# Statistics inside the first stage's updates, and maxima over two banks from a ring of seven

## The chip, the cores and the metric

The kernel runs on one core of a Trainium2 chip. The time is that of one execution on the device, in microseconds (us). TensorE (PE), VectorE (DVE), ScalarE (ACT) and GpSimd (POOL) each work through their own list of instructions, in order; semaphores tie the lists together. SyncE (SP) issues most DMAs.

## What is computed

The reference is a stack of four residual steps on `x` of 2048 tokens by 256 columns, each with a layer norm ahead of it: a projection with a gathered, scanned context; a linear layer with a router over 8 low-rank experts; self-attention with 16 heads of 16 columns over 2048 own keys and 1601 context keys; and a sorted mixture of 8 experts with top 2.

```
x = x + tanh(g_xattn[0]) * (rmsnorm(ln(x)) @ W_in.T + b_in + depool[plug])
x = x + tanh(g_ffn[0])   * (h @ base_w.T + base_b + 2 * (gates x lora)(h))      # h = ln(x)
q, k, v = split(ln(x) @ w_qkv.T); k, v = concat(context, own)
a = softmax(q @ k.T / 4) @ v                                                  # 2048 x 3649, 16 heads
x = x + tanh(g_xattn[1]) * (a @ w_proj.T + b_proj)
x = x + tanh(g_ffn[1])   * moe(ln(x))
```

## The kernel before, in words

Tokens lie in 16 tiles of 128 rows, and the first stages go over these.

Stage a projects the tokens (`project`), adds the result to X (`add_projected`, VectorE, one instruction of 256 columns a tile) and signals `updated["a"]`. When all 16 are added, VectorE adds the gathered context rows to tiles 0 to 3 and takes their mean and variance (`gathered_part`, `first_stats`: add, bn_stats, bn_aggr), then splits the transposed context keys (CP), then does the same with tiles 4 to 7. GpSimd adds the gathered rows of tiles 8 to 15 and signals `part_added`. The context rows and their bias come already multiplied by the gate.

Stage b and c run as one list of steps `s`, in which TensorE projects, turns the gated product `m64` and multiplies it with the experts' weights, while VectorE works on logits, gates and statistics of other tiles.

The attention is the long part. Its unit is a block: one group of 4 heads and 512 queries; there are 4 x 4 = 16 blocks. A block goes over 29 tiles of 128 keys (the last has 65). For each key tile `kt` TensorE makes, in the order that is written out by hand in its list:

- four products for maxima (`maxima`, L1373): queries as weights, 512 keys as the moving side, for the block after, some 7 key tiles ahead. VectorE takes the largest of 512 with one `reduce_max` each (L1074) into `mp`. A span of 65 keys left over is done for four query tiles in one bank (L1370, L1072).
- four products for scores (`scores`, L1398), one a head, 128 keys by 512 queries, with the negated maxima as added rows of the weights. ScalarE takes the exponential (L704) into PX, which has three buffers.
- the weighing (`weigh`, L1411) of the key tile before: eight instructions, four heads side by side, into `pv_ps`.

Heads (and halves) with s = 0 and s = 1 lie in different row groups of the array, so that two products next to each other in the order, one of each, can run at the same time.

The products take their place in PSUM so: maxima and the two kinds of transposes go round four banks (`ring`, `wait_ring`), scores round three (`score_slot`), `pv_ps` has one. A product waits until the bank's last user has been read: `mx_red` counts VectorE's maxima, `exp_done` ScalarE's exponentials. From tile 4 of the last block scores go round all seven.

At `kt == 2` the output of the block before, evacuated into oT, is transposed (`turn_out`) and taken out (`take_out`, L690), and normalised on VectorE at `kt == 5`. At `kt == 22` VectorE reduces `mp` to the block's maxima and splits them (`negated_maxima`), at `kt == 24` TensorE turns them (`turn_maxima`, L1382), ScalarE keeps them (`keep_turned`) and a DMA puts them beside the next queries. Before block 0, 36 key tiles' worth of maxima are taken with nothing beside them.

After attention come the output projection and the experts, which the change doesn't touch.

Of the kernel before, what the change touches and what calls it, by code (L numbers as in the profile page):

```python
# [44 lines left out]
E, RK, FF = 8, 64, 1024  # L45
NF = FF // P
# [26 lines left out]
def build(nc, a, out):  # L73
# [14 lines left out]
    with ctx:  # L88
# [7 lines left out]
        sc_ps = [ctx.enter_context(nc.psum_tensor(f"sc_ps{i}", [P, 512], F32)) for i in range(SB)]  # L96
        pv_ps = ctx.enter_context(nc.psum_tensor("pv_ps", [P, 512], F32))
        mx_ps = [ctx.enter_context(nc.psum_tensor(f"mx_ps{i}", [P, 2, 512], F32)) for i in range(2)]
# [53 lines left out]
        part_added = sem("part_added")  # L152
# [131 lines left out]

        def first_m(kt):

            return 4 * kt + kt % 2 * (kt < KT)

        def m_op(i, kt, k):

            n = 4 * LEAD + first_m(kt) + k
            return i + 1 + n // OPS, n % OPS

        def m_count(kt):
            return first_m(kt + 1) - first_m(kt)
# [4 lines left out]
        ring = []  # L300
        for i in range(-2, BLOCKS):
            for kt in range(NEGATE if i == -2 else 0, KT):
                for k in range(m_count(kt)):
                    ahead, n = m_op(i, kt, k)
                    if 0 <= ahead < BLOCKS:
                        ring.append(("m", ahead, n))
                    if k == 0 and kt == 2 and i >= 1:
                        ring.append(("out", i - 1, 0))
                if kt == TURN and 0 <= i + 1 < BLOCKS:
                    ring.append(("turn", i + 1, 0))  # L310
        ring.append(("out", BLOCKS - 1, 0))
        place = {slot: n for n, slot in enumerate(ring)}
        M_BANKS = [mx_ps[0][:, 0, :], mx_ps[0][:, 1, :], mx_ps[1][:, 0, :], mx_ps[1][:, 1, :]]

        def ring_bank(slot):
            return M_BANKS[place[slot] % 4]

        def wait_ring(pe, slot):

            at = place[slot] - 4  # L320
            if at < 0:
                return
            kind, i, n = ring[at]
            if kind == "m":
                pe.wait_ge(mx_red, i * OPS + n + 1)
# [5 lines left out]
        S_OPS = BLOCKS * KT * G  # L331
        S_WIDER = ((BLOCKS - 1) * KT + 4) * G
        S_BANKS = [*M_BANKS, *(b[:, :] for b in sc_ps)]

        def score_slot(n):
            return (n - S_WIDER) % len(S_BANKS) if n >= S_WIDER else 4 + n % SB

        score_bank, score_after, held = {}, {}, {}
        for n in range(S_OPS):
            slot = score_slot(n)  # L340
            score_bank[n] = S_BANKS[slot]
# [1272 lines left out]
```

## Time and profile before

| | |
|---|---|
| runs shown | 1650.52, 1652.58, 1659.85 us; median 1652.58 |
| profiled execution | 1655.11 us, span 1653.2 us |
| busy in the span | PE 94%, DVE 82%, ACT 68%, POOL 9% |
| chain that ended last | PE 75%, DVE 14%, ACT 7% |
| granted TensorE clock | 0.949 on average |

The span is the time between the first and the last instruction of the profile; the execution's own time is 1.9 us longer. Busy shares are averages over stages with different limits, so stages have to be read apart. The end of a matmul is modelled, and two at a time overlap, so a busy PE isn't one at its peak.

### The profile page before, as it was taken

How to read it: one execution, taken by the hardware profiler on the slowest of the kernel's cores; microseconds unless marked ns; L12 is line 12 of the kernel's file. 1: busy time of each engine (PE TensorE's matmuls, PEld its weight loads, DVE VectorE, ACT ScalarE, POOL GpSimd, SP SyncE). 2: the span in 40 equal slices, each digit the busy share in tenths (PEclk: the TensorE clock that was granted, in tenths of full speed). 3: DMA queues.
4: the chain of work that ended last, by engine and by line, in shares of the span. 5: the costliest groups of instructions: out<-in, count | busy, mean ns of one | idle time of the engine just before them, and what ended most of it. 6: DMA issues, size and time to landing. Idle time of an engine off the chain costs nothing.

```text
span 1653.2 us, 27352 instructions
## 1 busy us (share of the span) xinstructions
PE 1553.8 (94%) x10267; PEld 779.9 (47%) x10267; DVE 1362.8 (82%) x2669; ACT 1117.5 (68%) x2203; POOL 148.1 (9%) x182
## 2 busy tenths in 40 slices
PE   4799999999999999999999999999999999878993
PEld 3679544444444444444444444444444443247882
DVE  6776898999999999999999999999999993133554
ACT  3344004878888888888888888888888888954431
POOL 0500440000000000000000000000000000005652
PEclk9879656999999999999999999999999999999997
DMA  6423403000000110000003000000610000002225
GB/s 191 145 64 122 141 1 82 1 11 1 11 11 1 40 40 11 1 11 1 11 2 79 11 1 11 1 11 1 135 30 11 1 1 2 1 26 90 84 75 181
DMA packets 51753, 68.17 MB, mean 41 GB/s; under 512 B 21207, under 2 KB 32478, under 8 KB 51614
## 3 DMA queue, kind: packets, MB, share of 16 engines
q1 hardware_dynamic: 44444, 53.06, 11.1%
q0 software_dynamic: 5536, 12.35, 2.4%
q8 instruction: 82, 1.34, 0.4%
q10 hardware_dynamic: 1642, 1.01, 0.3%
q14 instruction: 49, 0.40, 0.1%
HBM read 43.26 MB, written 22.87 MB: 40 GB/s over the span
## 4 chain that ended last, share of the span: by engine, by line
PE 75%; DVE 14%; ACT 7%; issue 2%; DMA 1%; POOL 0%; SPq 0%; ACTq 0%; DVEq 0%; POOLq 0%
PE pv_ps L1411 25%; PE sc_ps L1398 18%; PE mx_ps L1373 16%; DVE mp L1074 8%; PE mx_ps L1222 7%; ACT PX L704 6%; PE sc_ps L1222 4%; PE pv_ps L1222 1%; PE mx_ps L1370 1%; PE mx_ps L1382 1%; PE sc_ps L1497 1%; PE mx_ps L1420 1%; PE sc_ps L1248 0%; PE mx_ps L1398 0%; DVE X L1209 0%
## 5 line engine op out<-in xcount | busy, mean ns | idle before, releaser
L1074 DVE TENSOR_REDUCE mp<-mx_ps 128x1 f32<-128x512 f32 x1792 | 1105.7, 681 | 51.9 <-PE mx_ps L1373 46.5
L704 ACT ACTIVATE PX<-sc_ps 128x512 f32<-128x512 f32 x1798 | 931.8, 604 | 217.8 <-PE sc_ps L1398 217.0
L1398 PE MATMUL sc_ps<-QS,KB 50*128 50x512 f32 x1798 | 590.0, 435 | 3.6 <-ACT PX L704 1.2
L1373 PE MATMUL mx_ps<-KB,QS 48*128 48x512 f32 x1792 | 572.7, 476 | 11.6 <-ACT raw L690 7.6
L1411 PE MATMUL pv_ps<-PX,Vg 128*32 128x512 f32 (+1 forms) x3712 | 499.0, 607 | 6.6 <-ACT PX L704 6.5
L1398 PEld LDWEIGHTS sc_ps<-QS,KB 50*128 50x128 f32 x1798 | 274.3, 184 | 289.9 <-ACT PX L704 273.2
L1373 PEld LDWEIGHTS mx_ps<-KB,QS 48*128 48x128 f32 x1792 | 278.5, 193 | 264.0 <-DVE mp L1074 197.5
L1411 PEld LDWEIGHTS pv_ps<-PX,Vg 128*32 128x32 f32 (+1 forms) x3712 | 75.7, 108 | 144.5 <-issue 98.6
L532 POOL COPY Vg<-V 128x256 f32<-128x256 f32 (+1 forms) x32 | 11.7, 377 | 934.9 <-PE pv_ps L1411 934.9
L741 ACT ACTIVATE GE<-mx_ps 128x1024 f32<-128x1024 f32 x39 | 37.9, 1024 | 46.1 <-PE mx_ps L1222 46.1
L552 POOL DMA_INDIRECT XG<-xn_d,slot_tok x39 | 38.0, 974 | 333.8 <-DMA xn_d<-xn 322.2
L676 ACT ACTIVATE mrow<-mx_ps 8x512 f32<-8x512 f32 x16 | 9.4, 586 | 80.1 <-PE mx_ps L1382 78.8
L1370 PEld LDWEIGHTS mx_ps<-KB,QS 48*128 48x128 f32 x256 | 35.5, 199 | 32.9 <-DVE mp L1074 30.0
L558 POOL DMA_INDIRECT y_d<-YS,slot_row x39 | 42.4, 1087 | 43.4 <-DVE YS L1187 37.3
L1105 DVE RECIPROCAL rcp<-raw 128x16 f32<-128x16 f32 x16 | 3.9, 243 | 51.1 <-ACT raw L690 51.1
L1370 PE MATMUL mx_ps<-KB,QS 48*128 48x66 f32 x256 | 39.8, 283 | 1.4 <-DVE mp L1074 0.6
L1222 PE MATMUL mx_ps<-UT,W 64*128 64x128 f32 x624 | 40.2, 278 | 0.0
L1222 PEld LDWEIGHTS mx_ps<-UT,W 64*128 64x128 f32 x624 | 36.4, 188 | 6.2 <-DVE UT L1170 5.3
L1222 PE MATMUL sc_ps<-GE,W 128*64 128x128 f32 x624 | 38.5, 276 | 0.0
L1170 DVE COPY UT<-sc_ps 128x256 f32<-128x256 f32 (+1 forms) x20 | 8.4, 418 | 34.2 <-PE sc_ps L1222 34.2
L734 ACT ACTIVATE XT<-sc_ps 128x512 f32<-128x512 f32 (+1 forms) x20 | 11.7, 587 | 34.7 <-PE sc_ps L1497 34.7
L1222 PEld LDWEIGHTS sc_ps<-GE,W 128*64 128x64 f32 x624 | 33.6, 137 | 2.6 <-issue 0.3
(215 smaller groups left out, 995.4 us busy)
## 6 DMA issues: line engine op xcount, KB each, us to landing
KB<-k_parts SPq DMA_DIRECT2D x56, 128.0 KB, 2.9
k_parts<-PB SPq DMA_DIRECT2D x8, 512.0 KB, 4.3
q_parts<-PB SPq DMA_DIRECT2D x8, 512.0 KB, 5.2
QS<-q_parts SPq DMA_DIRECT2D x32, 128.0 KB, 2.5
KB<-k_parts SPq DMA_DIRECT2D x56, 64.0 KB, 3.2
k_parts<-CP SPq DMA_DIRECT2D x2, 1664.0 KB, 8.5
X<-in_x SPq DMA_DIRECT2D x1, 2048.0 KB, 14.6
QS<-q_parts SPq DMA_DIRECT2D x32, 64.0 KB, 2.3
```

The source lines that it names most:

```text
L552: pool.indirect_dma_start(out=XG[j % XR][:, :], out_offset=None, in_=xn_d[:, :], in_offset=bass.IndirectOffsetOnAxis(ap=slot_tok[:, j:j + ...
L558: pool.indirect_dma_start(out=y_d[:, :], out_offset=bass.IndirectOffsetOnAxis(ap=slot_row[:, j:j + 1], axis=0), in_=YS[j % YR // 2][:, j % ...
L704: act.activation(PX[(KT * i + kt) % PR][0:r, h, :], score_bank[n][0:r, :], ACT.Exp, scale=D ** -0.5).then_inc(exp_done, 1)
L741: act.activation(GE[j % 4][:, :, :], mx_ps[j % 2][:, :, :], ACT.Gelu).then_inc(gelu_done, 1)
L1074: v.reduce_max(mp[:, 4 * t + q, c:c + 1], bank, AX).then_inc(mx_red, 1)
L1222: return pe.matmul(o, l, r, start=start, stop=stop)
L1370: ins = pe.matmul(bank[:, 66 * tt:66 * tt + 66], QS[qb][row, j, tt * P:(tt + 1) * P].bitcast(F32R), KB[g % 2][row, j, c * CH:KCOLS].bitcas ...
L1373: ins = pe.matmul(bank, QS[qb][row, j, t * P:(t + 1) * P].bitcast(F32R), KB[g % 2][row, j, c * CH:c * CH + CH].bitcast(F32R), start=True, ...
L1382: ins = pe.matmul(ring_bank(slot)[0:2 * MR * PAIRS, t * P:(t + 1) * P], mst[:, t, :, :, :].rearrange("p s r j -> p (s r j)"), ident, start ...
L1398: pe.matmul(score_bank[n][0:r, :], KB[g % 2][row, j, kt * P:kt * P + r].bitcast(F32R), QS[qb][row, j, :].bitcast(F32R), start=True, stop=T ...
L1411: ins = pe.matmul(pv_ps[32 * h:32 * h + 32, :], Vg[0:r, kt, h, :], PX[(KT * i + kt) % PR][0:r, h, :], start=kt == 0, stop=kt == KT - 1)
L1420: ins = pe.transpose(ring_bank(slot)[:, t * P:(t + 1) * P], oT[:, t * P:(t + 1) * P], ident)
```

## The change

In the front, the gathered part of all 16 tiles is added on VectorE, multiplied by the gate in the same instruction (so the multiplications of g_ini and b_in by the gate go, and GpSimd's eight adds). The statistics of tiles 0 to 3 stand between the additions of stage a: after tile 9 those of tile 0, after 11, 13 and 15 the next. Eight products into an unused bank (WARM_B) stand ahead of the first turned m64.

In attention, the seven banks become one tensor `ring_ps` and are handed out by a plan: each product takes the bank whose last use is oldest, and two maxima that are reduced together take two banks that lie side by side. Each product waits for that bank's last user, be it a maximum, an exponential, an output or a turned maximum. VectorE takes the maxima of two banks in one instruction of 1024 elements (`paired_maxima`): in an even tile two pairs; in an odd tile one single, one pair, one single. Even and odd are counted over all blocks (i * KT + kt). The score of the fourth head of an even tile moves behind that tile's weighing. The transposes of output and maxima move behind the weighing, and those of the maxima become `transpose`, four instructions in place of eight. ScalarE's copies of them move to where TensorE now makes them.

The core of the diff:

```diff
+        def plan_maxima(i, kt, *ks):
+            ahead = m_op(i, kt, ks[0])[0]
+            if not 0 <= ahead < BLOCKS:
+                return
+            at = len(set(red_at.values())) + 1
+            banks = [oldest[0]]
+            if len(ks) == 2:
+                low = min(range(RB - 1), key=lambda b: max(oldest.index(b), oldest.index(b + 1)))
+                banks = [low, low + 1]
+            for k, bank in zip(ks, banks):
+                n = m_op(i, kt, k)[1]
+                take(("m", ahead, n), bank)
...
         for i in range(-2, BLOCKS):
             for kt in range(NEGATE if i == -2 else 0, KT):
+                if i < 0:
+                    plan_maxima(i, kt, 0, 1)
+                    plan_maxima(i, kt, 2, 3)
+                elif (i * KT + kt) % 2 == 0:
+                    plan_maxima(i, kt, 0, 1)
+                    plan_scores(i, kt, 0, 1)
+                    plan_maxima(i, kt, 2, 3)
+                    plan_scores(i, kt, 2)
+                else:
+                    plan_maxima(i, kt, 0)
+                    plan_scores(i, kt - 1, 3)
+                    plan_scores(i, kt, 0, 1)
+                    plan_maxima(i, kt, 2, 3)
+                    plan_maxima(i, kt, 1)
+                    plan_scores(i, kt, 2, 3)
...
-            pool.wait_ge(updated["a"], NT)
-            for t in range(8, NT):
-                pool.wait_ge(gathered[t], 16)
-                pool.tensor_tensor(out=X[:, t, :], in0=GB[:, t, :], in1=X[:, t, :], op=ALU.add).then_inc(part_added, 1)
...
-            for t in range(4):
-                n = first_stats(t)
+            for t in range(4, NT):
+                add_projected(t)
+                if t >= 9 and t % 2:
+                    v.wait_ge(updated["a"], (t - 9) // 2 + 1)
+                    n = first_stats((t - 9) // 2)
             after(n)
             begin_newton(0)
+            v.wait_ge(updated["a"], NT)
...
                 root_step(2)
+                if new < NT:
+                    n_part = gathered_part(new)
                 root_step(3)
...
+            def paired_maxima(i, n):
+                c, t, j = SPANS[n // 2]
+                v.wait_ge(mx_mm, mm_at[i, n + 1])
+                both = both_banks(i, n)
...
+                    v.reduce_max(mp[:, 4 * t:4 * t + 4, c].rearrange("p (s j) -> p j s", s=2)[:, j], both, AX).then_inc(mx_red, 1)
...
+                if m == 0:
+                    for k in range(WARM_B):
+                        mm2(out_bank[3][:, 0:C], ident, hT[0][:, :, :].rearrange("p c t -> p (c t)"))
...
                 for kt in range(NEGATE if i == -2 else 0, KT):
-                    maxima_of(kt, 0, 1)
+                    if i < 0:
+                        maxima_of(kt, 0, 1, 2, 3)
+                    elif (i * KT + kt) % 2 == 0:
+                        maxima_of(kt, 0, 1)
+                        scores_of(kt, 0, 1)
+                        maxima_of(kt, 2, 3)
+                        scores_of(kt, 2)
+                    else:
+                        maxima_of(kt, 0)
+                        scores_of(kt - 1, 3)
+                        scores_of(kt, 0, 1)
+                        maxima_of(kt, 2, 3, 1)
+                        scores_of(kt, 2, 3)
+                    weigh_last(kt)
                     if kt == 2 and i >= 1:
                         turn_out(i - 1)
```

TensorE, before, in two key tiles of the attention loop. `mx_ps` holds maxima, `sc_ps` scores, `pv_ps` the weighing; in brackets the semaphores that a row waits for.

```order
L1373 MATMUL mx_ps0<-KB0,QS3 128x512 [waits mx_red] x2
L1373 MATMUL mx_ps1<-KB0,QS3 128x512 [waits mx_red]
L1398 MATMUL sc_ps1<-QS1,KB0 128x512 [waits exp_done]
L1398 MATMUL sc_ps2<-QS1,KB0 128x512 [waits exp_done]
L1373 MATMUL mx_ps1<-KB0,QS3 128x512 [waits mx_red]
```

Scores wait only for exponentials there, maxima only for maxima. TensorE after, in the same place, from an odd key tile to the next: L1425 are maxima, L1445 scores, L1458 the weighing.

```order
L1425 MATMUL ring_ps<-KB0,QS3 128x512 [waits mx_red]
L1445 MATMUL ring_ps<-QS2,KB0 128x512 [waits mx_red]
L1445 MATMUL ring_ps<-QS2,KB0 128x512 [waits exp_done] x2
L1425 MATMUL ring_ps<-KB0,QS3 128x512 [waits mx_red] x2
L1425 MATMUL ring_ps<-KB0,QS3 128x512 [waits exp_done]
L1445 MATMUL ring_ps<-QS2,KB0 128x512 [waits mx_red]
L1445 MATMUL ring_ps<-QS2,KB0 128x512 [waits exp_done]
L1458 MATMUL pv_ps<-PX1,Vg 32x512 [waits exp_done]
L1458 MATMUL pv_ps<-PX1,Vg 32x512 x3
L1425 MATMUL ring_ps<-KB0,QS3 128x512 [waits exp_done] x2
```

The last score but one ahead of the weighing now waits for a maximum (the single one that opened the tile), and the maxima behind the weighing for exponentials.

VectorE before, at the end of stage a, from the first set of statistics on.

```order
L959 TENSOR_TENSOR X<-attn,X 128x256 [waits gathered0,updated_a]
L964 BN_STATS bn<-X 128x6 [waits dve]
L966 BN_AGGR mv<-bn 128x2 [waits dve]
L959 TENSOR_TENSOR X<-attn,X 128x256 [waits gathered1]
L964 BN_STATS bn<-X 128x6 [waits dve]
```

VectorE after, in the same place.

```order
L961 SCALAR_TENSOR_TENSOR X<-ring_ps,gates,X 128x256 [waits a_out_mm] x2
L977 SCALAR_TENSOR_TENSOR X<-attn,gates,X 128x256 [waits gathered1,updated_a]
L983 BN_STATS bn<-X 128x6 [waits dve]
L985 BN_AGGR mv<-bn 128x2 [waits dve]
L961 SCALAR_TENSOR_TENSOR X<-ring_ps,gates,X 128x256 [waits a_out_mm] x2
```

The sets of statistics, which stood behind the last addition (L939 before, L961 after), now stand between additions.

## Rows read from the trace of the kernel before

**Rows 1.** Table by stage: stretch, its us, busy us of each engine, clock, DMA.
```profile
76.60:102.80 26.20, 24.33 (x81) 19.98 (x81) 18.36 (x92) 9.54 (x30) 6.18 (x8) 0.50 0.59 187
...
177.00:266.00 89.00, 88.04 (x177) 44.36 (x178) 87.32 (x151) 1.44 (x3) 34.94 (x41) 0.50 0.13 39
266.00:1390.00 1124.00, 1111.22 (x7248) 466.72 (x7247) 1051.97 (x1783) 915.18 (x1774) 9.10 (x24) 1.00 0.08 19
```
**Rows 2.** Chain that ended last, ahead of the loop: start, us, what.
```profile
216.09 29.90 DVE mp L1074 x50
```
**Rows 3.** Instructions in order of time, 831.8 to 837: start, us, engine, line, tiles.
```profile
831.84 1.07 PE L1411 MATMUL pv_ps<-PX,Vg 128*32 128x512 f32 x8
...
832.84 0.74 PE L1373 MATMUL mx_ps<-KB,QS 48*128 48x512 f32 x3
...
833.18 0.63 PE L1398 MATMUL sc_ps<-QS,KB 50*128 50x512 f32 x3
833.71 3.63 ACT L704 ACTIVATE PX<-sc_ps 128x512 f32<-128x512 f32 x7 [0.87 <-PE sc_ps L1398]
...
833.74 1.07 PE L1411 MATMUL pv_ps<-PX,Vg 128*32 128x512 f32 x8
...
836.41 0.50 PE L1398 MATMUL sc_ps<-QS,KB 50*128 50x512 f32 x1
...
836.84 0.64 PE L1411 MATMUL pv_ps<-PX,Vg 128*32 128x512 f32 x4
```
**Rows 4.** Waits, 600 to 1000: who for whom, us in total, times, longest.
```profile
PEld sc_ps L1398 <- ACT PX L704: 89.8, 182, 0.8
...
DVE mp L1074 <- PE mx_ps L1373: 14.2, 30, 0.8
```
**Rows 5.** Groups of VectorE by form, 300 to 1380: busy us, mean ns.
```profile
L1074 DVE TENSOR_REDUCE mp<-mx_ps 128x1 f32<-128x512 f32 x1606 | 993.0, 681 | 45.4 <-PE mx_ps L1373 40.1
L1072 DVE TENSOR_REDUCE mp<-mx_ps 128x4 f32<-128x260 f32 x56 | 23.7, 423 | 8.0 <-PE mx_ps L1370 8.0
```
**Rows 6.** Order of time, TensorE, weighings around the border of two blocks.
```profile
864.74 1.07 PE L1411 MATMUL pv_ps<-PX,Vg 128*32 128x512 f32 x8
...
876.73 1.06 PE L1411 MATMUL pv_ps<-PX,Vg 128*32 128x512 f32 x8
```
**Rows 7.** Order of time, TensorE, the turned output.
```profile
798.89 0.66 PE L1420 MATMUL mx_ps<-cst,oT 128*128 128x128 f32 x4
799.48 0.50 PE L1398 MATMUL sc_ps<-QS,KB 50*128 50x512 f32 x1
```
**Rows 8.** Order of time, VectorE, normalising and the step with mm.
```profile
807.98 0.24 DVE L1105 RECIPROCAL rcp<-raw 128x16 f32<-128x16 f32 x1
...
808.60 9.05 DVE L1074 TENSOR_REDUCE mp<-mx_ps 128x1 f32<-128x512 f32 x15
...
850.26 0.29 DVE L1083 TENSOR_REDUCE mm<-mp 128x16 f32<-128x128 f32 x1
850.58 0.69 DVE L1074 TENSOR_REDUCE mp<-mx_ps 128x1 f32<-128x512 f32 x1
```
**Rows 9.** Order of time, ScalarE, in the last block.
```profile
1438.00 2.07 ACT L704 ACTIVATE PX<-mx_ps 128x512 f32<-128x512 f32 x4
```
**Rows 10.** Chain that ended last, 60 to 108: start, us, what.
```profile
64.57 0.49 DVE X L939
65.09 0.43 DVE X L959
...
79.09 0.89 DVE X L959
...
90.34 3.41 PE mx_ps L1222 x10
...
94.39 3.41 PE mx_ps L1222 x10
```
**Rows 11.** Order of time, TensorE, first product behind the statistics.
```profile
70.02 1.11 PE L1298 MATMUL pv_ps<-cst,CK 128*128 128x128 f32 x4 [3.74 <-DVE CP L977]
```

More of the change, by code:

```diff
@@ L45 @@
 E, RK, FF = 8, 64, 1024
+RB = 7
 NF = FF // P
@@ new lines, in take @@
+        def take(slot, bank):
+            user_before[slot] = used_by.get(bank)
+            used_by[bank] = slot
+            bank_of[slot] = bank
+            oldest.remove(bank)
+            oldest.append(bank)
+        def plan_maxima(i, kt, *ks):
[10 more added lines that the diff above has]
+                take(("m", ahead, n), bank)
+                mm_at[ahead, n] = len(mm_at) + 1
+                red_at[ahead, n] = at
@@ L301, in build, with plan_scores @@
+        def plan_scores(i, kt, *heads):
+            for h in heads:
+                if i >= 0:
+                    take(("s", (i * KT + kt) * G + h, 0), oldest[0])
         for i in range(-2, BLOCKS):
             for kt in range(NEGATE if i == -2 else 0, KT):
[L303 to L308, printed above, removed]
+                if i < 0:
[13 more added lines that the diff above has]
+                    plan_scores(i, kt, 2, 3)
+                if kt == 2 and i >= 1:
+                    take(("out", i - 1, 0), oldest[0])
@@ L309, in build @@
                 if kt == TURN and 0 <= i + 1 < BLOCKS:
[L310 to L313, printed above, removed]
+                    take(("turn", i + 1, 0), oldest[0])
+        take(("out", BLOCKS - 1, 0), oldest[0])
         def ring_bank(slot):
-            return M_BANKS[place[slot] % 4]
+            return ring_ps[:, bank_of[slot], :]
@@ L329, in wait_ring, with score_bank @@
                 pe.wait_ge(mrow_ready, i + 1)
[L331 to L341, printed above, removed]
-            score_after[n] = held.get(slot)
-            held[slot] = n
+        def score_bank(n):
+            return ring_bank(("s", n, 0))
         def pair(i):
@@ L952, in _ @@
                                 in1=b_in[:, :].rearrange("p (h d) -> p d h", h=HEADS), op=ALU.add).then_inc(dep_ev, 1)
-            for t in range(4, NT):
-                add_projected(t)
-            v.wait_ge(updated["a"], NT)
             def gathered_part(t):
                 v.wait_ge(gathered[t], 16)
-                return steps(v.tensor_tensor(out=X[:, t, :], in0=GB[:, t, :], in1=X[:, t, :], op=ALU.add))
+                return steps(v.scalar_tensor_tensor(out=X[:, t, :], in0=GB[:, t, :], scalar=gates[:, 0:1], in1=X[:, t, :],
+                                                    op0=ALU.mult, op1=ALU.add))
             def first_stats(t):
@@ L1429, in _, with maxima_of @@
                     pe.wait_ge(ones_in, 32 * min(i // NQ + 1, 2))
-                def maxima_of(kt, first, last):
-                    for k in range(first, last):
+                def maxima_of(kt, *ks):
+                    for k in ks:
                         ahead, n = m_op(i, kt, k)
```

100 lines of the change are left out of this document (50 added, 50 removed).

## The prediction

> **What bounds the kernel now.** I read the page's groups first, then the table by stage, then single instructions of the stage that holds most of the time. The kernel spends 1124 of its 1653 us, from 266 to 1390, in the attention loop with maxima [rows 1]; the clock granted there is full. VectorE is 94% busy in it (1052 of 1124), so it looks like the bound. The reader is to see that it isn't quite: 50 maxima in a row take 29.90 us, 0.598 each, where nothing but VectorE limits them [rows 2]; eight of them, the work of two key tiles, would be 4.78 us. But the weighing of one key tile starts at 831.84, of the next at 833.74, of the one after at 836.84 [rows 3]: two tiles take 5.00, 4.985 on average over many such pairs. The waits name the reason: in 400 us the weight loads of scores sat 89.8 us for an exponential, VectorE only 14.2 for a matmul [rows 4]. The chain that closes runs in the program order of TensorE with three score banks. It holds a weighing (0.995 us until the next product can start, 831.84 to 832.84), matmul to consumer 0.53 (833.18 to the exponential at 833.71), consumer's end to the reload of its bank some 0.06, and 0.42 from a product that had to wait to the weighing behind it (836.41 to 836.84) [rows 3]. With the exponential's 0.6 these steps give: first score after a weighing, its exponential, the next one (0.53+0.49+0.59+0.05 = 1.66), a last product (0.42), a weighing (0.995), three short pairs of products (0.90), a weighing (0.995): 4.97. That is the measured cadence, so the steps are complete enough to be put together in another order.
>
> **The loop after the change.** A pair of maxima costs what one instruction of 1024 elements costs. By the two forms, 681 ns for 512 elements and 423 for 260 [rows 5], an element costs 1.02 ns: so 681+525 = 1.206 us for a pair, and since a single one's successor starts after 0.598, a pair's after 1.123. Bounds: 1.196, if two banks save nothing, and 1.066, if all fixed time of the second went. I take 1.123, the slope of the rows. In two tiles there are three pairs and two singles: 3 x 1.123 + 2 x 0.598 = 4.565 for VectorE alone, 0.22 less than 4.78.
>
> Does VectorE get to that? I follow the banks. In 205 of the 229 odd tiles of the plan, the score of head 2 is given the bank of the single maximum that opens the odd tile. (The bank numbers follow from the planner's loop in the diff.) From the start of the even tile's first pair A: A 1.123, second pair B 1.123, single C 0.681 to its end, 0.06 to reload, 0.42 until the weighing can begin, the weighing 0.995, then the next A's products, 0.53 until VectorE starts on them. Sum 1.123+1.123+0.681+0.06+0.42+0.995+0.53 = 4.93 us for two tiles. The other paths are shorter when laid beside it. With the odd tile's weighing at time 0: A's products 0.995, A 1.53, B 2.65, the even tile's weighing 2.12 (four pairs of products, 0.335 then 0.233 apart, and 0.33 to the weighing), the products of C at 3.115, ready at 3.64, before C's turn at 3.77; the second odd pair must wait for B's banks until 3.91, is ready at 4.44 and costs VectorE some 0.07; exponentials end 0.2 or more before their banks are asked for. So the stall moves rather than goes: two tiles cost 4.93 where they cost 4.985, though VectorE's own work falls by 0.22. There are about 207 such pairs of tiles: 11.4 us.
>
> The page "VectorE: DVE Perf Modes" of the Trainium skill (The TRN2 errata) gives a Vector instruction that reads PSUM 120 cycles beside its elements, at 0.96 GHz. By that a pair would follow after 1.19 us rather than 1.12, and the chain would be 4.93+0.14+0.06 = 5.13, slower than now; but by the same rule a single one would take 0.658, and the trace shows 0.598 [rows 2], so here I go by the rows.
>
> **Between blocks.** A block of 29 tiles takes 75.27 us, 3.0 over 14.5 x 4.985. I see it in the starts of weighing around the border: the four intervals from 864.74 to 876.73 make 11.99, where two periods are 9.97, so 2.0 us too much [rows 6]. One cause is that evenness is counted within the block, and 29 is odd, so two even tiles meet; the other is the turning of the output in tile 2. After the change evenness is counted globally, so the first cause goes. What stays: the four transposes occupy TensorE 0.59 (798.89 to 799.48) [rows 7] and now stand behind a weighing, 0.59 on the path in odd tiles, 0.45 in even ones (0.13 of slack): 0.5. The turned maxima, four instructions instead of eight: 0.5. The normalising takes VectorE from 807.98 to 808.60, 0.62 [rows 8], on the path in odd tiles, 0.27 less in even ones: 0.5. The step with mm holds 0.32 (850.26 to 850.58) [rows 8], and two short ones: 0.35. The short last key span: about 0.1. Sum 1.95; a block is then 14.5 x 4.93 + 1.95 = 73.4, 1.83 less (0.8 of it is the 11.4 above). For thirteen full blocks 23.8; for block 0, partly at half clock, 1.4; for the last 22 tiles with maxima 1.4; for the seven tiles behind them, where only the mixed parity goes, 2.0; block 15 loses the same 2.0 at its start and nothing after, as there ScalarE's exponentials are 2.07 per tile before and after [rows 9]. Sum 30.6.
>
> **Maxima ahead of the loop.** From 177 to 266 VectorE is 98% busy at half clock [rows 1]; 70 pairs of 2 x 0.598 become 1.123: 0.073 x 70 = 5.1 us. TensorE needs about 0.75 per pair there, so it doesn't take over.
>
> **The first stages.** The last product is added at 64.57 and TensorE then idles 3.74 us, until 70.02, behind VectorE's statistics of four tiles [rows 10, 11]. Those go between the additions, one set of 0.99 us per two additions that lie 2.17 apart, each 0.48 busy: it fits, if the gathered rows have landed by then; only the last set stays. Gain 3.1. The next four sets run beside GpSimd's adds, with 0.89 where the same instruction takes 0.43 alone [rows 10]; with GpSimd's eight adds gone, 1.4 is won. Against this: eight additions of 0.43 more in VectorE's steps, of which nothing is hidden once the clock is full and VectorE sets the step: 3.4; and eight products of 256 columns on TensorE ahead of the first turned gate: 16 instructions, 3.4 us at full clock, 6.8 at half, of which 0.9 was waited anyway. A step at half clock takes 4.05 us (90.34 to 94.39) [rows 10], of which the five long products of 3.41 would halve; as VectorE then sets the step I count 1.0 won a step, the addition included. Bounds: if the clock stays full through the shorter gap, the front wins 4.5; if it stays half as long as now (76.6 to 102.8) [rows 1], it loses 3. I take 0.5 won, since TensorE still waits for VectorE between its few products from 66 on.
>
> The matmul page of the Trainium skill ("TensorE: Matmul & The Clock Gate", What's actually happening) says that activity releases the clock and that idle time throttles it; what the trace shows is that from 76.6 to 102.8 TensorE was busy for 24.3 of 26.2 us at half clock before the rise [rows 1]. By the page's rule the added products would win about 4 us; by the trace alone they are as likely only work. No term uses it.
>
> **Sum.** 30.6 + 5.1 + 0.5 = 36.2 us, from the profiled execution's 1655.1: 1618.9. That execution was 2.5 above the median of the runs shown, so I predict 1616 us, 2.2% less than 1652.6.
>
> **Rivals.**
> First, *VectorE really becomes the bound*: if the wait for C's bank is covered (a shorter reload, or a plan whose other patterns matter more), a pair of tiles costs VectorE's own 4.565 and the 0.07 for B's banks, 4.64. Then 207 x 0.29 = 60 us more go: 1556. For it speaks VectorE's 94%; against it that the chain above closes in nine of ten odd tiles. Half of it is 1586.
> Second, *two banks save nothing*: a pair costs 1.196 again. The chain holds A and B: 4.93+0.146 = 5.08, 207 x 0.146 = 30 us back, and the 5.1 of the maxima ahead: 1651, no change.
> Third, the slower one, *TensorE's even half becomes what C waits for*: the products of an even tile go out two by two on different row groups. If the shared banks break these pairs, because the two banks of a pair come free at different times and each product pays the 0.335 of a product that starts afresh, three of them add 0.1 to 0.2 each; beyond 0.13 in all, C comes late, and beyond 0.13+0.17 = 0.30 the whole gain is gone. At 0.45 a pair of tiles costs 5.25 and the time is 1616+66 = 1682. For it speaks that seven banks serve three engines in one strict order, where a full bank of maxima now holds up the scores behind it; against it that each bank is asked for at least 0.2 us after it comes free, but for C's and B's.
> Fourth, *the front loses*: as forecast with the front at +3, 1620; it changes the time, not the verdict.
>
> **How the numbers follow.** My chain or something between it and VectorE's bound (1595 to 1640): 0.62, the front's two outcomes within it. VectorE as the bound (below 1595): 0.12. Nothing saved (1640 to 1661): 0.15. The even half late (over 1661): 0.11. Of the first, all is faster by over 0.5%, which a measurement of this kernel can just tell from no change (8 us); of the third a quarter. So faster 0.78, same 0.11, slower 0.11. The range holding eight in ten is 1585 to 1650.
>
> **What would show it.** In the profile after: maxima over two banks of about 1.21 us each and 1.12 apart when one follows the other; starts of weighing repeating every 4.93 us, the longer part in the odd tile; weight loads of scores waiting for a maximum, not for an exponential, as the largest wait of TensorE; VectorE idle some 0.2 to 0.3 us per two tiles just ahead of the even tile's first pair; blocks of 73.4 us; the stretch of maxima alone 5 us shorter; TensorE's gap at 66 gone. I am wrong if the weighing repeats under 4.75 (the bank of C isn't on the path), or over 5.05 (see there whether pairs cost 1.2 apart, or whether C waits for its product).

## The result, and the profile after

The changed kernel takes 1634.93 us (median of four runs, 1631.38 to 1638.31), the kernel before 1656.21 beside it. The ratio is 0.9871, 95% interval 0.9841 to 0.9901: 1.3% faster. The forecast was 1616 us, 2.2% less than before; the time lies inside its range of 1585 to 1650. The profiled execution took 1638.31 us, span 1636.1, mean granted clock 0.952. The spans of the two profiled executions differ by 17.1 us, where the working of the prediction came to 36.2.

First the chain that ended last, from the page of the changed kernel, by engine and by line:

```profile
PE 55%; DVE 38%; ACT 4%; issue 2%; DMA 1%; POOL 0%; SPq 0%; DVEq 0%; POOLq 0%; ACTq 0%
```

VectorE stood in 14% of that chain before; its maxima are now a main part. The table by stage of the changed kernel answers to [rows 1] (stretch, its us, busy us of PE, PEld, DVE, ACT, POOL, granted clock, DMA share, GB/s):

```profile
70.60:80.80 10.20, 6.27 (x22) 5.13 (x22) 8.05 (x33) 5.92 (x14) 4.64 (x5) 0.50 0.74 277
80.80:102.80 22.00, 20.84 (x115) 15.79 (x114) 18.23 (x105) 9.52 (x36) 0.00 (x0) 1.00 0.45 125
173.00:257.00 84.00, 61.17 (x178) 26.66 (x182) 83.30 (x79) 4.92 (x9) 34.94 (x41) 0.50 0.16 44
257.00:1377.00 1120.00, 1083.96 (x7213) 410.33 (x7205) 1016.77 (x1139) 919.07 (x1780) 9.14 (x24) 0.99 0.08 19
```

The half clock that lasted from 76.6 to 102.8 in [rows 1] ends at 80.8. VectorE is 91% busy in the loop with maxima, where it was 94%. Its groups by form, 300 to 1370, answer to [rows 5] (busy us, mean ns of one, idle time ahead and what ended it):

```profile
L1110 DVE TENSOR_REDUCE mp<-ring_ps 128x2 f32<-128x1024 f32 x604 | 722.3, 1222 | 62.7 <-PE ring_ps L1425 52.6
L1099 DVE TENSOR_REDUCE mp<-ring_ps 128x1 f32<-128x512 f32 x384 | 261.6, 681 | 9.7 <-PE ring_ps L1425 9.4
```

The waits of the same 400 us as in [rows 4] (who for whom, us in total, times, longest):

```profile
PEld ring_ps L1425 <- DVE mp L1110: 71.2, 104, 0.9
...
PEld ring_ps L1425 <- ACT PX L730: 41.2, 52, 0.8
...
PEld ring_ps L1445 <- DVE mp L1099: 24.4, 72, 0.9
DVE mp L1110 <- PE ring_ps L1425: 18.9, 60, 0.9
```

Before, 89.8 us of weight loads of scores ended with an exponential. Now the scores (L1445) wait for a single maximum (L1099), and the largest wait is that of the maxima's own products for VectorE.

Now one period of two key tiles in order of time, all engines (start, us, what):

```profile
829.03 2.36 DVE L1110 TENSOR_REDUCE mp<-ring_ps 128x2 f32<-128x1024 f32 x2
...
830.59 0.73 PE L1445 MATMUL ring_ps<-QS,KB 50*128 50x512 f32 x3
...
831.30 0.68 DVE L1099 TENSOR_REDUCE mp<-ring_ps 128x1 f32<-128x512 f32 x1
...
831.54 0.73 PE L1425 MATMUL ring_ps<-KB,QS 48*128 48x512 f32 x3 [0.21 <-DVE mp L1110]
832.04 0.18 PEld L1445 LDWEIGHTS ring_ps<-QS,KB 50*128 50x128 f32 x2 [0.21 <-DVE mp L1099]
...
832.07 1.23 DVE L1110 TENSOR_REDUCE mp<-ring_ps 128x2 f32<-128x1024 f32 x1
...
832.47 1.07 PE L1458 MATMUL pv_ps<-PX,Vg 128*32 128x512 f32 x8
833.21 0.68 DVE L1099 TENSOR_REDUCE mp<-ring_ps 128x1 f32<-128x512 f32 x1
...
833.47 0.50 PE L1425 MATMUL ring_ps<-KB,QS 48*128 48x512 f32 x2
...
834.04 1.23 DVE L1110 TENSOR_REDUCE mp<-ring_ps 128x2 f32<-128x1024 f32 x1
```

This is the chain of the prediction, link by link: A and B from 829.03, C at 831.30, its bank reloaded for a score at 832.04 (the release named is L1099), the weighing at 832.47, the next products at 833.47, the next A at 834.04. It closes after 5.01 us, not 4.93; the commonest value of some 400 such distances in the loop is 5.00. VectorE stands idle from 833.89 to 834.04, 0.15 us, and 0.2 in the median period.

A block's length is seen where ScalarE evacuates the output; three in a row:

```profile
633.22 0.60 ACT L706 ACTIVATE oT<-pv_ps 128x512 f32<-128x512 f32 x1
...
708.32 0.59 ACT L706 ACTIVATE oT<-pv_ps 128x512 f32<-128x512 f32 x1
...
782.57 0.60 ACT L706 ACTIVATE oT<-pv_ps 128x512 f32<-128x512 f32 x1
```

75.10 and 74.25: with evenness counted over all blocks, two lengths alternate, one block having the long half of a period more. Their mean over the loop is 74.7 (medians 75.13 and 74.26), where a block took 75.2 to 75.4 before.

Where the 17.1 us between the two spans come from, each figure a difference of starts in the two traces:

| | before | after | difference | forecast |
|---|---|---|---|---|
| first maximum, front before it | 177.6 | 171.05 | -6.5 | -0.5 |
| first maximum to first weighing | 90.5 | 85.4 | -5.1 | -5.1 |
| block 0, first weighing to evacuation | 76.6 | 78.3 | +1.7 | -1.4 |
| the next 13 blocks | 978.6 | 971.3 | -7.3 | -23.8 |
| block 14 | 73.97 | 70.95 | -3.0 | -3.4 |
| block 15 | 60.94 | 61.18 | +0.2 | -2.0 |
| behind it, to the end | 195.0 | 197.9 | +2.9 | 0 |

(Forecasts are parts of the prediction's sum. The last part is what is left of the span behind the last evacuation. The +2.9 stands beside 17.0 us at half clock in it, 1439.3 to 1446.2 and 1480.3 to 1490.5, against 10.2 before.)

### The profile page after: what moved, and what is told of

Read it like the earlier page. It is cut to its first block, busy times and chain, and to the rows that moved or that the text cites. A ratio compares the mean times of both kernels' runs of the same rounds, so it can differ in the third digit from the quotient of the medians.

```text
span 1636.1 us, 26537 instructions
## 1 busy us (share of the span) xinstructions
PE 1491.5 (91%) x10219; PEld 701.4 (43%) x10219; DVE 1325.3 (81%) x1961; ACT 1119.1 (68%) x2203; POOL 141.7 (9%) x174
## 4 chain that ended last, share of the span: by engine, by line
PE 55%; DVE 38%; ACT 4%; issue 2%; DMA 1%; POOL 0%; SPq 0%; DVEq 0%; POOLq 0%; ACTq 0%
DVE mp L1110 29%; PE pv_ps L1458 17%; PE ring_ps L1425 15%; PE ring_ps L1271 11%; PE ring_ps L1445 8%; DVE mp L1099 2%; ACT PX L730 2%; PE pv_ps L1271 1%; PE ring_ps L1422 1%; PE ring_ps L1545 1%; PE ring_ps L1467 1%; PE ring_ps L1434 0%; PE ring_ps L1297 0%; DVE X L1258 0%; DVE attn L1142 0%
## 5 line engine op out<-in xcount | busy, mean ns | idle before, releaser
L730 ACT ACTIVATE PX<-ring_ps 128x512 f32<-128x512 f32 (+1 forms) x1856 | 960.3, 603 | 202.9 <-PE ring_ps L1445 198.9
L1110 DVE TENSOR_REDUCE mp<-ring_ps 128x2 f32<-128x1024 f32 x698 | 830.5, 1221 | 69.8 <-PE ring_ps L1425 59.4
L1425 PE MATMUL ring_ps<-KB,QS 48*128 48x512 f32 x1792 | 499.0, 481 | 52.1 <-DVE mp L1110 33.5
L1458 PE MATMUL pv_ps<-PX,Vg 128*32 128x512 f32 (+1 forms) x3712 | 498.7, 609 | 8.8 <-ACT PX L730 8.1
L1445 PE MATMUL ring_ps<-QS,KB 50*128 50x512 f32 (+1 forms) x1856 | 481.3, 436 | 6.9 <-DVE mp L1099 5.6
L1425 PEld LDWEIGHTS ring_ps<-KB,QS 48*128 48x128 f32 x1792 | 206.9, 193 | 500.4 <-DVE mp L1110 212.2
L1099 DVE TENSOR_REDUCE mp<-ring_ps 128x1 f32<-128x512 f32 x396 | 269.8, 681 | 12.6 <-PE ring_ps L1425 12.4
L1445 PEld LDWEIGHTS ring_ps<-QS,KB 50*128 50x128 f32 (+1 forms) x1856 | 207.3, 185 | 104.8 <-DVE mp L1099 64.9
L1458 PEld LDWEIGHTS pv_ps<-PX,Vg 128*32 128x32 f32 (+1 forms) x3712 | 73.2, 108 | 155.8 <-issue 84.9
L765 ACT ACTIVATE GE<-ring_ps 128x1024 f32<-128x1024 f32 x39 | 37.9, 1023 | 48.0 <-PE ring_ps L1271 48.0
L1271 PE MATMUL ring_ps<-UT,W 64*128 64x128 f32 x624 | 41.0, 282 | 0.0
L1422 PEld LDWEIGHTS ring_ps<-KB,QS 48*128 48x128 f32 x256 | 28.1, 199 | 27.6 <-DVE mp L1110 14.3
L1271 PE MATMUL ring_ps<-GE,W 128*64 128x128 f32 x624 | 38.5, 276 | 0.0
```

The costliest lines, as they stand in the source:

```text
L730: act.activation(PX[(KT * i + kt) % PR][0:r, h, :], score_bank(n)[0:r, :], ACT.Exp, scale=D ** -0.5).then_inc(exp_done, 1)
L765: act.activation(GE[j % 4][:, :, :], mx_ps[j % 2][:, :, :], ACT.Gelu).then_inc(gelu_done, 1)
L1099: v.reduce_max(mp[:, 4 * t + q, c:c + 1], bank, AX).then_inc(mx_red, 1)
L1110: v.reduce_max(mp[:, 4 * t:4 * t + 4, c].rearrange("p (s j) -> p j s", s=2)[:, j], both, AX).then_inc(mx_red, 1)
L1271: return pe.matmul(o, l, r, start=start, stop=stop)
L1422: ins = pe.matmul(bank[:, 66 * tt:66 * tt + 66], QS[qb][row, j, tt * P:(tt + 1) * P].bitcast(F32R), KB[g % 2][row, j, c * CH:KCOLS].bitcas ...
```

## Experiments

### Is C in the chain, or is it VectorE's work?

Two kernels leave out the same work at different places; both compute the maximum over only half of some spans.

```diff
-  v.reduce_max(mp[:, 4 * t + q, c:c + 1], bank, AX)
+  v.reduce_max(mp[:, 4 * t + q, c:c + 1], bank[:, 0:256] if n % 4 == 0 else bank, AX)   # C
```

> The changed kernel, with the single maximum that opens an odd tile (C) taken over 256 of its 512 columns; the other columns are left out. Chain theory: C's bank is what the score of head 2 waits for, so C's 0.27 us less come off the chain until the next one closes (second pair, its banks, the odd pair's products, the scores behind them, weighing): 2 x 1.14 + 0.08 + 0.06 + 0.34 + 0.23 + 0.33 + 0.995 + 0.57 = 4.88. Weighing repeats every 4.88 us in place of 5.00. Rival, VectorE's whole work is the bound: 5.00 - 0.27 = 4.73. Rival, TensorE and ScalarE alone set it: 5.00.

```diff
+  v.reduce_max(mp[:, 4 * t + q, c:c + 1], bank[:, 0:256] if n % 4 == 1 else bank, AX)   # F
```

> The changed kernel, with the single maximum that closes an odd tile (F) taken over 256 of its 512 columns; the other columns are left out. Chain theory: F isn't on the chain, the cadence stays at 5.00 us for two tiles and VectorE idles 0.27 more ahead of the even tile's first pair. Rival, VectorE's whole work is the bound: 4.73, the same as with the other half left out. Rival, TensorE and ScalarE alone: 5.00.

With C halved (e1): 1616.65 us, the period 4.87, blocks 73.2 on average. With F halved (e2): 1633.87 us, the period 5.00, blocks 74.55. (Each is one execution; the period is the commonest value in its loop.) The groups of VectorE by form, with C halved:

```profile
L1110 DVE TENSOR_REDUCE mp<-ring_ps 128x2 f32<-128x1024 f32 x604 | 722.5, 1222 | 91.0 <-PE ring_ps L1425 79.3
L1099 DVE TENSOR_REDUCE mp<-ring_ps 128x1 f32<-128x512 f32 x192 | 130.6, 680 | 0.0
L1099 DVE TENSOR_REDUCE mp<-ring_ps 128x1 f32<-128x256 f32 x192 | 79.9, 416 | 10.2 <-PE ring_ps L1425 10.0
```

and with F halved:

```profile
L1110 DVE TENSOR_REDUCE mp<-ring_ps 128x2 f32<-128x1024 f32 x603 | 721.2, 1222 | 107.1 <-PE ring_ps L1425 101.3
L1099 DVE TENSOR_REDUCE mp<-ring_ps 128x1 f32<-128x256 f32 x192 | 79.5, 414 | 0.0
```

The reader is to see that 264 ns less on C gave 0.13 us a period and the rest went into idle time ahead of the pairs (91.0 against 62.7). The expectation had the odd tile's second pair, which waits for B's banks, as the next to close, with 4.88. Of the same 264 ns less on F, 51 us in all, 44 went into idle time ahead of the pairs (107.1 against 62.7), and the period stayed. That decides against VectorE's sum of work and for the chain through C.

### What a pair saves

```diff
-  v.reduce_max(mp[:, 4 * t:4 * t + 4, c]..., both, AX).then_inc(mx_red, 1)
+  v.reduce_max(mp[:, 4 * t + j, c:c + 1], both[:, 0, :], AX)
+  v.reduce_max(mp[:, 4 * t + 2 + j, c:c + 1], both[:, 1, :], AX).then_inc(mx_red, 1)
```

> The changed kernel, each two-bank maximum as two instructions of one bank, banks and waits as they are. Chain theory: the pairs A and B of an even tile lie on the chain, 2 x (1.196 - 1.138) = 0.12 a pair of tiles, the odd pair is beside it: cadence 5.12, and over 207 pairs of tiles 24 us, with 70 x 0.06 = 4 ahead of the loop: 28 us slower than the changed kernel, a ratio to before of about 1.004. Rival, VectorE's whole work is the bound: 3 x 0.058 = 0.17, cadence 5.17 and 40 us slower, 1.011. Rival, pairs bring nothing: as the changed kernel, 0.987.

With every pair split (e3): 1671.31 us, ratio 1.0097 (1.0074 to 1.0121), the period 5.13, undisturbed blocks 76.36. So pairs are worth some 0.13 us a period, as expected with A and B in the chain (5.12) and not VectorE's whole work (5.17); and without them the new order and its banks are slower than the kernel before (5.13 against 4.985). The ratio by itself would speak for that rival: its interval holds the 1.011 and not the 1.004 of the chain. In the profiled execution the 13 blocks took 998.0 us, 26.8 more than in the changed kernel; 5.4 of these belong to something that none of the theories had: the clock fell to half twice within the loop. What is left is 1.65 a block, where the chain gives 14.5 x 0.12 = 1.7 and the rival 2.5. The other three executions have no trace; their mean clocks, 0.948 to 0.952, are like its 0.951. The table by windows around the first:

```profile
560.00:646.10 86.10, 82.24 (x553) 31.41 (x554) 81.23 (x136) 70.21 (x135) 0.64 (x2) 1.00 0.17 43
646.10:652.90 6.80, 6.80 (x32) 2.40 (x30) 4.57 (x7) 4.31 (x9) 0.00 (x0) 0.50 0.01 5
652.90:740.00 87.10, 82.67 (x551) 31.26 (x551) 80.70 (x136) 69.43 (x134) 0.00 (x0) 1.00 0.02 6
```

TensorE was 95% busy both ahead of the fall and behind it, so a long idle stretch doesn't explain it. The block that holds it took 79.49 us, its neighbours of the same length 76.84: 2.65 us for 6.8 at half.

### The front

```diff
-        WARM_B = 8
+        WARM_B = 0
```

> The changed kernel without the eight products ahead of the first turned gate. Theory that these products end the half clock: the half clock then lasts about as long as before, some 25 us from 70.6 on, the steps take 4.05 us, and the maxima start 3 to 6 us later than in the changed kernel (170.5): 3 to 6 us slower. Rival, the denser front does it, and the products are only work: the maxima start up to 3 us earlier and the whole is up to 3 us faster.

Without the products (e4): 1633.37 us, ratio 0.9872 (0.9851 to 0.9893), as with the products. The half clock came in two pieces, 71.8 to 78.7 and 82.1 to 85.5, 10.2 us together, as long as in the changed kernel; the first maximum was at 169.2, 1.8 us earlier. No gain from the products is to be seen.

The kernel before with the new front alone (in diff form: the hunks of stages a and b, none of attention):

> The kernel before with the new first stages alone (statistics between the additions, the gathered rows added by VectorE, GpSimd's eight adds gone, the eight warm products); attention, its banks and its single maxima stay as before. If the front's 6.6 us are the front's own, the stretch of maxima starts at about 170.5 instead of 177.06, and everything behind keeps its lengths: 91.1 us to the first weighing, 75.27 a block, so 1655.2 - 6.6 = 1648.6 us, ratio 0.996. Rival: the front's earlier start is given back in the loop (loads that land in the same time as before, another phase of the clock): then the maxima start at 170.5 but the time is within 2 us of 1655. Third: part of the front's gain came from the banks or the pairs of the new loop: maxima start later than 173.

With the front alone (e5): 1656.42 us (ten runs, 1646.97 to 1658.13), ratio 0.9982, interval 0.9953 to 1.001. In the profiled execution the first maximum came at 171.5 and the first weighing at 262.1, 6.0 us earlier than before: the front's gain is its own. But the loop took 5.1 us longer, though its blocks had the lengths of before, except the two in which the clock fell (76.8 and 64.9 us, where 75.3 and 60.9 were measured before):

```profile
1167.40:1170.80 3.40, 3.40 (x15) 1.17 (x14) 1.86 (x3) 2.12 (x4) 0.00 (x0) 0.50 0.87 189
1392.70:1402.90 10.20, 9.88 (x38) 2.88 (x36) 0.77 (x3) 5.88 (x13) 0.00 (x0) 0.50 0.00 1
```

Behind the loop 3.0 us more went. So in that execution the rival held: what the front won the clock took back. Two of its ten runs, at a mean granted clock of 0.958 instead of 0.952, took 1647 us, so it isn't always so. The interval holds 1: in the timed runs the front by itself isn't clear of no change, and its gain is read from the trace alone.

Three more kernels take the front apart.

```diff
             for t in range(4, NT):
                 add_projected(t)
-                if t >= 9 and t % 2:
-                    n = first_stats((t - 9) // 2)
             v.wait_ge(updated["a"], NT)
+            for t in range(4):
+                n = first_stats(t)
```

> The changed kernel with the statistics of the first four tiles back behind all additions, as before; the gathered rows still added by VectorE, the warm products kept. What is open is what brought the maxima's start from 177.06 to 170.5, 2.1 us above my best case. If it was the gap of TensorE at 66 us (3.74 against 0.8), the gap comes back and with it 3 us, and the half clock lasts as long as before (to some 100), steps of 4.05: start of maxima near 177. Rival: the clock came back early because VectorE and TensorE work densely from 70 on (no wait for GpSimd's adds): then only the 3 us of the gap return: near 173.5, the half clock ends near 84.

```diff
+            for t in range(8, NT):
+                pool.tensor_tensor(out=X[:, t, :], in0=GB[:, t, :], in1=X[:, t, :], op=ALU.add).then_inc(part_added, 1)
```

> The changed kernel with GpSimd's eight adds (and the scaling of two small vectors ahead of them) as before, the statistics still between the additions. If GpSimd's adds beside VectorE's statistics and TensorE's late first products made the long stretch at half clock, the half clock lasts to some 100 again and the maxima start near 174; if the gap at 66 made it, the half clock ends near 84 here too, the steps of 2.5 us stay, and the maxima start at 170.5 to 172.

The third is the first of these with `WARM_B = 0`:

> The run with the statistics behind the additions, and the eight warm products left out as well; GpSimd's adds stay gone. So far the half clock at 70 lasted 13.7 us with the gap and the products, 10.2 with the products and GpSimd's adds but no gap, 10.2 in two pieces with neither gap nor products, and 34.1 in the kernel before, with the gap and GpSimd's adds and no products. If behind a gap of 4 us the products are what brings the clock back, the half clock lasts some 34 us again and the maxima start at 177 or later. If VectorE adding the gathered rows itself is what shortened it, it stays at 10 to 17 us and the maxima start at 173 to 175.

Order of time on TensorE, the first product behind the last addition: in the changed kernel,

```profile
67.17 0.66 PE L1347 MATMUL pv_ps<-cst,CK 128*128 128x128 f32 x4 [0.81 <-DVE CP L1000]
```

and with the statistics back behind the additions, which answers to [rows 11]:

```profile
70.63 1.01 PE L1346 MATMUL pv_ps<-cst,CK 128*128 128x128 f32 x4 [3.96 <-DVE CP L999]
```

| | gap | GpSimd adds | products | half clock at 70 | first maximum | time |
|---|---|---|---|---|---|---|
| before | yes | yes | no | 34.1 | 177.6 | 1655.1 |
| changed | no | no | yes | 10.2 | 171.05 | 1638.3 |
| e4_no_warm | no | no | no | 10.2 | 169.2 | 1631.2 |
| e9_stats_behind | yes | no | yes | 13.7 | 174.6 | 1642.1 |
| e10_pool_adds | no | yes | yes | 10.2 | 170.8 | 1636.8 |
| e12_gap_no_warm | yes | no | no | 13.7 | 171.2 | 1634.8 |

(Everything here is of the profiled executions, one of each kernel.) By the table the gap is worth 2.0 us (e12 against e4) to 3.5 (e9 against the changed kernel), the products cost 1.8 without the gap and 3.4 with it, and GpSimd's adds cost nothing when the gap is gone.

How much of that is clear of chance shows in the other traces. Nine executions have this same front: the changed kernel and e1, e2, e3, e5, e6, e7, e8 and e11. Their first maximum came between 170.2 and 175.2, mostly because stage a ended later in some; from the last product of stage a to the first maximum they took 105.9 to 108.1 us, with 6.8 to 13.7 at half clock. The same stretch took 113.4 in the kernel before, 110.0 in e9, 107.0 in e12, 106.2 in e10 and 105.2 in e4. So the kernel before stands clear of the nine, the gap's cost is clear in e9 (1.9 above the slowest of the nine), and the products win nothing (e4 lies below all nine, and e12 3.1 below e9). GpSimd's adds, and 13.7 us at half clock against 10.2, lie within the spread.

None of these brings the half clock of 34 us back by itself, and neither does the attention of the kernel before (e5, 10.2). What is left is the gap and GpSimd's adds together, which only the kernel before has; that combination was not run by itself, and the kernel before was profiled once, so what made its half clock long stays open.

### Where VectorE's and TensorE's holes can be used

The chain has two holes. TensorE waits in the odd tile for the banks of B (0.21 us ahead of 831.54 in the period above), and VectorE ahead of the even tile's A, some 0.2. The extras of a block, about 2.2 us, stand elsewhere. Three kernels move them (one execution each). The transposes:

```diff
                         scores_of(kt, 0, 1)
+                        if kt == (2 if i % 2 else 3) and i >= 1:
+                            turn_out(i - 1)
+                        if kt == (24 if i % 2 else 25) and i + 1 < BLOCKS:
+                            turn_maxima(i + 1)
                         maxima_of(kt, 2, 3, 1)
```

> The changed kernel with the four transposes of the output and those of the maxima moved from behind a weighing into the odd tile ahead of its second pair of products, where TensorE waits some 0.3 us for the banks of pair B (831.2 to 831.54 in the changed kernel's trace); ScalarE takes them out ahead of the next even tile's first exponential, where it waits 0.6. Chain theory: 0.59 of transposes cost 0.3 less each, 0.6 a block, 15 blocks: 9 us less, 1629 (from 1638.3 profiled), blocks near 74.1 instead of 74.7. Rival: the slot that the turning takes in the ring of seven banks holds up the single maximum or the first pair behind it, so nothing is won: 1638 or more.

VectorE's steps:

```diff
-                    if kt == 5 and i >= 1:
-                        normalise_out(i - 1)
+                    if i >= 1 and kt == 5 + (i % 2 == 0):
+                        n_rcp = normalise_out(i - 1)            # reciprocal only
+                    if i >= 1 and kt == 7 + (i % 2 == 0):
+                        multiply_out(i - 1, n_rcp)
+                    # the maximum over spans: kt == 22 + i % 2; both negations: kt == 24 + i % 2
```

> The changed kernel with VectorE's extra work put where VectorE waits for the even tile's first pair (0.23 us): the reciprocal and the multiplication of the normalising apart, ahead of two even tiles, the maximum over spans and the two negating steps ahead of two even tiles, for which the table of maxima has two buffers. Chain theory: of 0.24 + 0.43 + 0.29 + 0.33 = 1.29 us a block 4 x 0.23 = 0.9 are covered; so far 0.56 or 0.32 of the normalising and about 0.5 of the rest were on the path, now 0.2 + 0.06 + 0.1: some 0.5 less a block, 15 blocks: 7 us less, 1631, no more than 2 us at the maxima's start. Rival: VectorE's 0.23 of waiting is only where it stands in line, and its work decides: no gain, 1638.

> Both moves of the two runs before this one together. If the places are independent, the gains add up: 9 + 7 = 16 us less, 1622, blocks near 73.6. Rival: the two moves use one and the same slack (the wait of the odd tile): the gain is that of the larger alone, 1629 or more.

The transposes (e6): 1626.28 us, blocks 74.15 on average, 0.55 less each (0.6 expected). VectorE's steps alone (e7): 1641.00 us, in an execution in which the clock fell twice within the loop (2.7 and 5.4 us more in two blocks) and stage a ended some 3 us later than in the changed kernel's. By its undisturbed blocks the move won 0.3 us a block where 0.5 was expected. The blocks with i even fell from 74.26 to 73.54, those with i odd rose from 75.13 to 75.3. The order of time in an odd block says why:

```profile
692.19 0.17 DVE L1126 TENSOR_SCALAR mst<-mm 128x16 fp32r<-128x16 f32 x1
692.39 0.17 DVE L1130 SCALAR_TENSOR_TENSOR mst<-mm,mst 128x16 fp32r<-128x16 f32 x1
692.62 0.31 PEld L1452 LDWEIGHTS ring_ps<-cst,mst 128*8 128x8 f32 x4 [1.55 <-DVE mst L1130]
692.62 0.60 PE L1452 MATMUL ring_ps<-cst,mst 128*8 128x128 f32 x4 [0.64 <-DVE mst L1130]
```

TensorE turns the maxima at the end of tile 24 there, but the negated maxima that it turns are now made only ahead of the next tile's A: it stands 0.64 us idle for them, and A's products stand behind it. The expectation had not asked who waits for the moved step. In even blocks the negation comes a tile earlier, and the gain of 0.7 is there.

Both together, where the odd block turns its maxima two tiles later, in tile 26, and so doesn't wait (e8): 1618.63 us in the first run, though the clock was at half for 10.2 us in one block. Timed:

> The changed kernel with the transposes moved into the odd tile and VectorE's extra steps moved to the even tiles' starts, timed. Its blocks were 72.87 and 74.18 us where the changed kernel's are 74.26 and 75.13: 1.17 less a block, 17.5 in all. Chain theory: 1634.9 - 17.5 = 1617, ratio to the kernel before 0.976 to 0.978. Rival: the one profile was a lucky one and denser work makes the clock fall more often inside the loop, which gives a part back: 1622 to 1630.

The same kernel again (e11), median of four: 1615.19 us (1613.01 to 1617.04), ratio to the kernel before 0.9739 (0.9701 to 0.9777). Three evacuations in a row, 74.00 and 72.89 apart, where the changed kernel has 75.10 and 74.25:

```profile
624.46 0.60 ACT L711 ACTIVATE oT<-pv_ps 128x512 f32<-128x512 f32 x1
...
698.46 0.59 ACT L711 ACTIVATE oT<-pv_ps 128x512 f32<-128x512 f32 x1
...
771.35 0.61 ACT L711 ACTIVATE oT<-pv_ps 128x512 f32<-128x512 f32 x1
```

And the transposes in their new place:

```profile
773.52 0.72 PE L1468 MATMUL ring_ps<-QS,KB 50*128 50x512 f32 x3
...
774.18 0.66 PE L1490 MATMUL ring_ps<-cst,oT 128*128 128x128 f32 x4
...
774.77 0.50 PE L1448 MATMUL ring_ps<-KB,QS 48*128 48x512 f32 x2
...
775.67 1.06 PE L1481 MATMUL pv_ps<-PX,Vg 128*32 128x512 f32 x8
```

From this tile's first products to its weighing 2.15 us pass; without transposes it is 1.88 (830.59 to 832.47 in the changed kernel). So 0.27 of the 0.59 stay on the path. This kernel is faster than the kernel before and than the changed one.

## Why the prediction was right, and where it was wrong

- *What bounds the loop, and that the stall moves to C's bank:* shown, by the chain in the trace and by the pair of runs with C and F halved. One sign of it was wrong: the largest wait of TensorE was to be that of scores for a maximum; it is 24.4 us in 400, and that of the maxima's own products for VectorE is 71.2.
- *A pair of maxima:* 1.123 us was taken from the slope of the rows, 1.13 to 1.14 came out (28.36 us for 25 in a row ahead of the loop; 829.03 to 831.30 for two). The second bank costs 0.54, not 0.525. By the Trainium skill, "VectorE: DVE Perf Modes" (The TRN2 errata), a pair would follow after 1.19, by estimate; the trace lies nearer the rows than that. (The prediction's 5.13 by that rule has 0.06 too much: C stands in the chain with its whole length, 0.681, and the rule gives 0.658.)
- *The period of two tiles, 4.93:* this is the step that failed. It came to 5.00, or 5.01 in the period shown, where 4.985 was measured before. C's leg to the reload was right (0.74); the others stood a little under their real size: A 1.14, B 1.13, 0.43 to the weighing, 1.00 for it, and 0.57 rather than 0.53 from A's products to A (833.47 to 834.04). That last one is the largest. The 0.53 was read from an exponential's start [rows 3]; of the maxima that VectorE waited for in the kernel before, 157 of 241 started 0.56 to 0.57 behind their product and 74 after 0.53 to 0.54, and 291 of 341 pairs after 0.56 to 0.57. What decides between the two isn't shown. No leg is off by over 0.05, together it is 0.08; the gain forecast for the period was 0.055. The old period was measured and the new one was a sum of seven legs; it can't be read closer than its legs are, and 11.4 us hung on it. It was no gain, but a loss of some 3 (207 periods of 0.015).
- *Between blocks:* 3.0 us of extras were to become 1.95 and became 2.2 (74.7 less 14.5 x 5.00). By this sum the loop's whole gain is from here: 0.57 a block for 13 blocks, against the 1.83 forecast. Which of the extras gave it (evenness over all blocks, four instructions instead of eight, the new places) no run takes apart.
- *Block 0:* it was to win 1.4 and lost 1.7. The loop begins 11.6 us earlier, but full clock returned at 272.0 instead of 276.9, so 15.5 us of the block ran at half clock instead of 8.8. The prediction gave the front's and the maxima's gain in full and did not ask where the clock's edge would lie. The edge lies elsewhere in other executions of the same loop: in e12, with the same loop and its first weighing at 256.7 (256.5 in the changed kernel), full clock returned at 262.1 and block 0 took 74.7, 1.9 less than before.
- *Block 15:* it was to win 2.0 and lost 0.2, with 3.4 us at half clock in it. In e4, where the clock didn't fall there, it took 59.9, 1.0 less than before.
- *Maxima ahead:* 5.1 forecast, 5.1 measured.
- *The front:* 0.5 forecast within -3 and +4.5; 6.5 came. The gap at 66 went as worked out (3.74 to 0.81). The half clock ended at 80.8 rather than 102.8, and at full clock the steps between the turned gates took some 2.5 us each rather than 4.05. The upper bound of 4.5 already had the clock full; what it had too small is the 1.0 that a step wins, the addition included, which came to 1.5. The eight additions cost nothing that can be seen: in e10, where they are GpSimd's, the first maximum comes only 0.25 us earlier. The products cost 1.8 to 3.4, where they were priced at 2.5 to 5.9, and did not bring the clock back. By the rule that activity releases the clock, in the Trainium skill, "TensorE: Matmul & The Clock Gate" (What's actually happening), they were to win some 4 us in the prediction; the runs without them show no such gain.
- *Behind the loop:* nothing was forecast, 2.9 us were lost, with 17.0 us at half clock instead of 10.2. In e4, with 10.2 there, that part took 195.2, as before.

So direction, bound and mechanism held, and the size, 1.3% instead of 2.2%, missed by the period and by the clock. That the time is as near as it is owes something to chance: the front's 6 us more than forecast stood in for a part of the 22 that the loop gave less. Of these 22, some 17 are the period and the extras, and the rest lies in blocks 0 and 15, nearly all of it the clock of that one execution, which was the slowest of the four timed. The rival that two banks save nothing is out (split pairs cost 0.13 a period), VectorE as the bound is out (F), and TensorE's even half is on time: C follows B without a gap, at 831.30.

## What to carry to other kernels

When a change reorders a chain that is closed by several short waits, give the forecast of its period the error of the sum of its legs, and if the gain is smaller than that, count it as nothing. To learn whether an engine's sum of work or one instruction's place decides, shorten the same amount of work in two places: 0.26 us less at C gave 0.13, at F nothing. Once the chain is known, put what happens once a block into the holes of the engine that would run it, with the one that must be waited for a tile later: that took another 1.2% off the time.

## What the runs showed of the hardware

The granted clock falls to half inside the attention loop in ten of the fourteen profiled executions, at other times in each, for 3.4 to 13.7 us. Eight falls lie where maxima are taken, with TensorE 95 to 99% busy in the 9 to 17 us ahead of them: at 646.1 and 1106.9 (e3), 1167.4 (e5), 1072.3 (e6), 929.3 and 1229.7 (e7), 918.6 (e8) and 929.4 (e10). Five lie in block 15, with TensorE 84 to 90% busy: at 1377.9 (the changed kernel), 1373.7 (e2), 1392.7 (e5), 1381.5 (e9) and 1374.9 (e12). The kernel before, e1, e4 and e11 show none. What a fall costs can be read from the lengths of blocks:

| at half, us | block, us | same block undisturbed | lost |
|---|---|---|---|
| 3.4 (e6) | 76.27 | 74.71 | 1.6 |
| 6.8 (e3) | 79.49 | 76.84 | 2.65 |
| 6.8 (e10) | 77.86 | 75.17 | 2.7 |
| 10.2 (e8) | 78.43 | 74.02 | 4.4 |
| 13.7 (e7) | 80.55 | 75.17 | 5.4 |

About 0.4 us for each us at half. Differences between executions of one kernel fit this price: the kernel before took from 1649.1 us (mean clock 0.956) to 1664.2 (0.945) in one series. 0.011 of the clock over 1650 us is some 36 us more at half, which at 0.4 each makes 14.5 of the 15.1 us. The comparison of two single profiles should be made stage by stage for that reason, not by their ends. What makes the clock fall there isn't shown.
